# Rounding magnitudes by a curve on ScalarE, moved low parts and products, and transposes in TensorE's pauses

## The chip, the cores and the metric

The kernel runs on the 8 cores of one Trainium2 chip, in one launch. Each core has five engines with queues of their own: TensorE (PE in the profile; its weight loads are PEld), VectorE (DVE), ScalarE (ACT), GpSimd (POOL) and SyncE (SP, which here issues transfers). They meet at semaphores. The metric is the device time in microseconds (us) of the slowest core. It was 255.6 us before (median of three runs, 255.2 to 255.66).

## The reference

The input x is 4 sequences of 1024 tokens with 256 features. Three residual steps follow each other, each on a layer-normed x:

- a feed-forward at half weight, whose three matrix products (256 to 704 twice, gate and up, then 704 to 256) quantize both their operands to FP4 in blocks of 16: a block's scale is its largest magnitude over 6, and a value over its scale is rounded to 0, 0.5, 1, 1.5, 2, 3, 4 or 6, midpoints to the lower one. The hidden value is silu(gate) times up, and it is quantized too;
- a block with a Mamba-2 mixer (input projection to z, x, B, C and dt; a convolution of four taps; silu; the state recurrence; a gated norm; the output projection) and an MLP with gelu of 1024 hidden features;
- the same quantized feed-forward again, with the same weights.

```python
scale = max(max(|xb|) / 6, 1e-12);  idx = searchsorted(MID, |xb / scale|)
q = GRID[idx] * sign(xb) * scale
gate, y = fp4_linear(x, w_gate), fp4_linear(x, w_up)
h = silu(gate) * y;  return fp4_linear(h, w_down)
```

## The kernel before, in words

A core owns half a sequence, 512 tokens (4 tiles of 128), and computes the first feed-forward for all 8 tiles of its sequence, as the recurrence needs what comes before (the "prefix", 4 tiles). Every matrix product in full precision is made of three: an operand is split in a high part of reduced precision and the low rest, and high by high, low by high and high by low are added (`matmul3`, L304 to L306).

**Quantizing.** The trick for rounding to the FP4 grid is to add and subtract a number of the right size: the normalized value y gets a "magnitude" beside it, |y| times 2^22, written in bf16, at least 1.5 times 2^22 (the coarse steps grow with it). ScalarE makes it (`magnitude`, L330, one pass), VectorE raises it to the least step (`at_least_one_step`, L333), VectorE adds it to y (codes), and POOL subtracts it again and multiplies by the block's scale. For weights there are six jobs j of 128x768: `amax` (L386), `quantize` (the block's inverse and scale by `scales`, L320, L321, L324, and the product with the inverse, L399), `magnitude`, `codes` (L333, L407), POOL's L419 and L422, then TensorE turns the result (`turn_weights`, transposes by `turn`, L311), ScalarE copies the high part (L448), TensorE subtracts it, and ScalarE copies the low rest (L453, `rest_weights`). The normalized weights y_w of all jobs share one place. The same is done with each tile of x (L599 to L637 on VectorE, L535 and L537 on POOL) and of the hidden h (L581 `h_product`, L603, L623, L333, L647 on VectorE; L549 and L552 on POOL; turned by `turn_h`, split by L707 and L712 on ScalarE).

**The order.** There is no planner: the list PLAN names stages, and every engine runs its own part of each stage in the order of the list. `first_ffn k` is one step of a pipeline over tiles: hidden tile k - 1 is quantized, tile k goes through gate and up, tile k - 2 through down, and x of tile k + 2 is quantized. A step has slots (1 to 6) into which other stages are put. In the start stage, steps -4 to 1 stand between the six weight jobs. Around step 2 and later the low parts of the later matrices are made: `high n` is ScalarE's copy, `low n` the rest, by VectorE for 0 to 7 (L489; 4 to 7 are of the output projection) and by POOL for 8 to 15 (L496; the MLP's matrices). After tile 7's steps come the channels (`channel` is a product of the input projection for 128 features and its convolution on VectorE), dt (a logarithm worked out in small POOL operations), z, silu and the state.

**Queues.** SP issues the six weights' loads, with x tiles 0 and 1 between the second and third, and then the four later matrices. ScalarE issues the other three pairs of x tiles, after a wait for the second weight (L363). The exponent (two small operations on 8 columns, L1006 and L1008, whose results the mixer's decay uses) stands on VectorE after step 1.

Of the kernel before, what the change touches and what calls it, by code (L numbers as in the profile page):

```python
# [5 lines left out]
ALU = mybir.AluOpType  # L6
# [26 lines left out]
MAGIC = 2.0 ** 22  # L33
TIE_DOWN = 1.0 + 2.0 ** -21
# [70 lines left out]
def build(nc, x, ln1_w, ln1_b, ln2_w, ln2_b, in_w, conv_w, conv_b, dt_bias, a_log, d_param, norm_w,  # L105
          out_w, fc_w, fc_b, proj_w, proj_b, gate_w, up_w, down_w, carried, out):
    with ExitStack() as top:
# [12 lines left out]
        ident, minus_ident = sb("ident", [P, P]), sb("minus_ident", [P, P], F32R)  # L120
        neg_half, eps, first_use = sb("neg_half", [P, 1]), sb("eps", [P, 1]), sb("first_use", [P, 1])
# [129 lines left out]
        w_chains = [sem(f"w_chain{j}") for j in range(2)]  # L251
        w_abs_ready, w_codes_ready, w_code_ready, w_row_ready, w_turned_ready = (
# [65 lines left out]
        def scales(dve, ch, amax, inv, scale, used=None, sign=-1):  # L318
# [5 lines left out]
            dve.tensor_scalar(scale, amax, sign / 6.0, sign * SCALE_MIN, ALU.mult, ALU.min if sign < 0 else ALU.max)  # L324
# [41 lines left out]
        def load_quantized(sp):  # L366
            for j, (src, part, at) in enumerate(jobs):
                if j == 2:
                    load_x(sp, 0)
# [7 lines left out]
                if part == 1:  # L377
                    rest = F - SPLIT - rows
                    sp.dma_start(w[j][0:rest, rows // P * D:WIDTH], src[SPLIT + rows:F, :]).then_inc(w_in[j], 16)

        def amax_dve(dve, j):
            ch = Chain(dve, w_chains[j % 2], j // 2, 5)
# [6 lines left out]
        def quantize_dve(dve, j):  # L389
            ch = Chain(dve, w_chains[j % 2], j // 2, 5)  # L390
            ch.k = 1
            ch.last()

            def used():
                if j >= 3:
                    dve.wait_ge(w_row_ready, j - 2)

            scales(dve, ch, w_amax[j % 2], w_inv[j % 2], w_scale[j % 3][:, :], used, -1 if jobs[j][2] is None else 1)
# [1686 lines left out]
```

## Time and profile before

| | us |
|---|---|
| median of three runs | 255.6 |
| the profiled execution | 254.83 |
| span of its slowest core, core 1 | 253.1 |
| spans of the eight cores | 250.7 to 253.1 |
| mean granted clock of the cores | 0.973 to 0.986 |
| PE busy in core 1 | 206.6 (82%) |
| DVE busy | 193.1 (76%) |
| ACT busy | 151.8 (60%) |
| POOL busy | 143.4 (57%) |

The span runs from a core's first instruction to its last; the rest of the execution's time lies outside. All rows are of core 1 but where another is named. In a timeline each row is an instruction, with its start and length in us, its engine and line, and in brackets how long the engine was idle before and what it waited for; xN are instructions told as one. L numbers are lines of the kernel. The names of tiles are buffers', which several uses share (gu is a PSUM bank in which the weights' y_w lies at the start). The granted clock is a share of 2.4 GHz.

### The profile page before, as it was taken

To read this page: it belongs to the slowest core of one execution; us is meant where nothing else is said; L and a number is where in the kernel's file an instruction comes from. 1 tells how busy PE (TensorE), PEld (TensorE's weight loads), DVE (VectorE), ACT (ScalarE), POOL (GpSimd) and SP (SyncE) were. 2 spreads that over 40 slices of the span, in tenths; PEclk is the share of its full clock that TensorE was granted. 3 is DMA by queue.
4 is the path that set the end of the run, shared out by engine and by line. 5 is a ranking of instruction groups with operands and counts; after the bars stand their busy time and mean duration, and the time that the engine had idled before them with its cause. 6 is when DMAs were issued, how large, how long until landed. Compare 5 with 4: busy or idle time off the path is not lost.

```text
span 253.1 us, 3651 instructions; the slowest of 8 cores (250.7 to 253.1 us)
## 1 busy us (share of the span) xinstructions
PE 206.6 (82%) x1174; PEld 165.2 (65%) x1174; DVE 193.1 (76%) x419; ACT 151.8 (60%) x335; POOL 143.4 (57%) x206
## 2 busy tenths in 40 slices
PE   0043864969999999699888999999998997999984
PEld 0022653858888888587556646567698996777874
DVE  3699999996988969867779755766966467799861
ACT  2235465548777867759949778833475475644641
POOL 3176767775588685982786647746422313536640
PEclk9999997688999999889999999999999999999999
DMA  5999500000000000000000000000000000000011
GB/s 153 240 316 285 143 0 0 4 1 0 0 3 0 1 0 3 0 0 1 3 0 0 0 21 3 1 1 3 0 1 3 0 3 0 0 1 3 0 41 41
DMA packets 8050, 8.07 MB, mean 32 GB/s; under 512 B 2592, under 2 KB 7200, under 8 KB 8032
## 3 DMA queue, kind: packets, MB, share of 16 engines
q1 hardware_dynamic: 7216, 7.06, 9.7%
q10 hardware_dynamic: 816, 0.79, 1.2%
q8 instruction: 9, 0.15, 0.2%
q14 instruction: 9, 0.07, 0.1%
HBM read 7.19 MB, written 0.52 MB: 30 GB/s over the span
## 4 chain that ended last, share of the span: by engine, by line
PE 38%; DVE 28%; POOL 12%; ACT 12%; issue 5%; DMA 3%; SPq 1%; DVEq 0%; POOLq 0%; ACTq 0%
PE gu L304 6%; PE gu L306 5%; PE gu L305 5%; POOL hq L549 4%; POOL hq L552 4%; PE hT_ps L311 4%; DMA X<-in_L_attn_x 3%; PE hT_ps L1514 3%; DVE h_room L647 2%; DVE h_room L581 2%; PE gu L1504 2%; DVE w L407 2%; ACT h_magic L330 1%; ACT d_h L1680 1%; PE xd L304 1%
## 5 line engine op out<-in xcount | busy, mean ns | idle before, releaser
L304 PE MATMUL gu<-gu_hi,f_xT_hi 128*128 128x512 f32 (+1 forms) x72 | 30.6, 424 | 1.8 <-DVE w L407 0.7
L305 PE MATMUL gu<-gu_lo,f_xT_hi 128*128 128x512 f32 (+1 forms) x72 | 28.8, 400 | 0.0
L306 PE MATMUL gu<-gu_hi,f_xT_lo 128*128 128x512 f32 (+1 forms) x72 | 28.7, 399 | 0.0
L549 POOL TENSOR_TENSOR hq<-h_magic,h_room 128x704 f32<-128x704 bf16 (+1 forms) x12 | 18.5, 1545 | 12.3 <-DVE h_room L647 12.3
L535 POOL TENSOR_TENSOR xq<-x_magic,f_xn 128x256 f32<-128x256 bf16 x12 | 8.3, 690 | 22.3 <-DVE f_xn L637 22.3
L311 PE MATMUL gu<-ident,wq 128*128 128x128 f32 x24 | 5.3, 367 | 18.7 <-POOL wq L422 16.2
L304 PE MATMUL xd<-dn_hi,hT_hi 128*128 128x256 f32 x60 | 19.2, 320 | 1.4 <-ACT hT_lo L722 0.7
L304 PEld LDWEIGHTS gu<-gu_hi,f_xT_hi 128*128 128x128 f32 x72 | 14.7, 204 | 4.4 <-issue 0.9
L305 PE MATMUL xd<-dn_lo,hT_hi 128*128 128x256 f32 x60 | 17.4, 289 | 0.0
L306 PE MATMUL xd<-dn_hi,hT_lo 128*128 128x256 f32 x60 | 17.3, 289 | 0.0
L552 POOL TENSOR_TENSOR hq<-hq,scale 128x704 f32<-128x704 f32 (+1 forms) x12 | 16.2, 1350 | 0.9
L311 PEld LDWEIGHTS gu<-ident,wq 128*128 128x128 f32 x24 | 4.2, 194 | 19.2 <-issue 16.3
L306 PEld LDWEIGHTS gu<-gu_hi,f_xT_lo 128*128 128x128 f32 x72 | 14.6, 203 | 2.5
L305 PEld LDWEIGHTS gu<-gu_lo,f_xT_hi 128*128 128x128 f32 x72 | 14.8, 205 | 1.3
L419 POOL TENSOR_TENSOR wq<-w_magic,w 128x768 f32<-128x768 bf16 x6 | 9.9, 1654 | 7.6 <-DVE w L407 7.6
L311 PE MATMUL hT_ps<-ident,hq 128*128 128x128 f32 x56 | 9.9, 288 | 5.3 <-POOL hq L552 3.4
L330 ACT ACTIVATE w_magic<-gu 128x768 bf16<-128x768 f32 x6 | 4.9, 812 | 15.2 <-DVE gu L399 8.1
L304 PEld LDWEIGHTS xd<-dn_hi,hT_hi 128*128 128x128 f32 x60 | 12.0, 200 | 2.5 <-ACT hT_lo L722 1.6
L1689 DVE TENSOR_TENSOR d_h_lo<-d_h,d_h_hi 128x256 fp32r<-128x256 f32 x16 | 7.3, 460 | 6.8 <-ACT d_h_hi L1683 6.6
L581 DVE TENSOR_TENSOR h_room<-h_room,gu 128x704 f32<-128x704 f32 x12 | 10.5, 871 | 2.4 <-ACT h_room L664 2.4
L526 POOL TENSOR_TENSOR f_ve<-f_mv,eps 128x1 f32<-128x1 f32 x12 | 2.3, 190 | 17.5 <-DVE f_mv L574 17.5
L305 PEld LDWEIGHTS xd<-dn_lo,hT_hi 128*128 128x128 f32 x60 | 12.0, 201 | 0.0
(351 smaller groups left out, 768.5 us busy)
## 6 DMA issues: line engine op xcount, KB each, us to landing
in_raw<-in_L_attn_in_proj_w SPq DMA_DIRECT2D x1, 1160.0 KB, 13.2
fc_raw<-in_L_attn_fc_w SPq DMA_DIRECT2D x1, 1024.0 KB, 17.3
pj_raw<-in_L_attn_proj_w SPq DMA_DIRECT2D x1, 1024.0 KB, 19.3
X<-in_L_attn_x ACTq DMA_DIRECT2D x3, 256.0 KB, 13.3
w<-in_L_ffn_w_down SPq DMA_DIRECT2D x2, 352.0 KB, 9.1
out_raw<-in_L_attn_out_proj_w SPq DMA_DIRECT2D x1, 512.0 KB, 15.4
out_x<-X SPq DMA_DIRECT2D x4, 128.0 KB, 1.7
w<-in_L_ffn_w_gate SPq DMA_DIRECT2D x1, 384.0 KB, 4.0
```

What stands on the lines that cost most here:

```text
L304: pe.matmul(out, w_hi, m_hi, start=start, stop=False, skip_group_check=shared)
L305: pe.matmul(out, w_hi, m_lo, start=False, stop=False, skip_group_check=shared)
L306: return pe.matmul(out, w_lo, m_hi, start=False, stop=stop, skip_group_check=shared)
L311: m = pe.matmul(bank[:, n * P:(n + 1) * P], src, ident[:, :], is_transpose=True, start=(n == 0), stop=False, skip_group_check=True)
L330: return act.activation(magic, y, ACT.Abs, scale=MAGIC)
L419: pool.tensor_tensor(wq[j % 2][:, :], w_magic[j % 3][:, :], w[j][:, :], ALU.subtract)\
L535: pool.tensor_tensor(xq[:, par], x_magic[:, par], f_xn[:, par], ALU.subtract).then_inc(xcode_ready, 1)
L549: pool.tensor_tensor(hq[:, odd, cols], h_magic[:, odd, cols], h[:, odd, cols], ALU.subtract)\
L552: pool.tensor_tensor(blocks(hq[:, odd, cols], FP4_BLOCK), blocks(hq[:, odd, cols], FP4_BLOCK), spread(scale[:, odd, a // FP4_BLOCK:NBH], F ...
L581: dve.tensor_tensor(h[:, i % 2], g_act[:, i % 2], gu[i % 2][:, F:2 * F], ALU.mult).then_inc(gu_used, 1)
L1514: m = pe.matmul(yi[:, hd * HD:(hd + 1) * HD], mix[:, hd, :], dtx[:, hd, :], start=False, stop=(hd == NH - 1), skip_group_check=True)
L1689: dve.tensor_tensor(d_h_lo[:, q % RING, :], d_h[:, q % RING, :], d_h_hi[:, q % RING, :].bitcast(F32), ALU.subtract).then_inc(d_hlo_ready, 1)
```

## The change

What it does, in the order of the kernel:

1. The weights' magnitude, and that of the first three tiles of x (CURVED_X), is a smooth curve, a constant times y squared plus 1.2 times 2^22, in two passes of ScalarE: Square, a wait on its own semaphore, then Identity with a bias from memory. VectorE's floor is left out for these nine.
2. `quantize` is split in `inverse` and `normal`, and the stages at the start stand in another order: an inverse directly behind its maximum, a normal behind the codes of the weight before it, step -1 ahead of the third weight's turn and of magnitude 4, magnitude 3 ahead of rest_weights 1.
3. The loads of x tiles 2 to 7 go to SP: one pair ahead of the fourth weight, two pairs behind the last.
4. The scales of hidden tile 0 are written through a pattern of 15 by 4 (`uneven`).
5. The exponent moves from VectorE to POOL.
6. `keep_going` puts transposes of the identity, whose result nobody reads, into TensorE's queue: 14 ahead of the fifth weight's turn, 16 ahead of the turn of hidden tile 0, 12 ahead of that of tile 7, 5 ahead of the first turn of x in the second feed-forward, 6 ahead of the MLP's last product. The turn's wait for its data then stands behind them.
7. The low parts 4 to 7 (VectorE) move from steps 5 to 7 to behind the last own convolution; 8 to 11 (POOL) from ahead of step 8 to behind step 9, where 12 stands; 13 to where 14 and 15 stand.
8. The product z 1 moves next to z 0, ahead of dt of the own tiles; channel 4's product moves ahead of the second own convolution, its output stays behind pre_turn 0; z 2's product stands ahead of pre_turn 1.

```diff
+CURVE, LEAST = 0.18 ** 0.5 * 2.0 ** 11, 1.2 * MAGIC
+CURVED_X = 3
...
+        def keep_going(pe, bank, n):
+
+            for _ in range(n):
+                pe.matmul(bank[:, 0:P], ident[:, :], ident[:, :], is_transpose=True, start=True, stop=True)
...
+        def uneven(ap):
+
+            return ap.rearrange("p (a b) -> p a b", b=4)
...
-            dve.tensor_scalar(scale, amax, sign / 6.0, sign * SCALE_MIN, ALU.mult, ALU.min if sign < 0 else ALU.max)
+            dve.tensor_scalar(uneven(scale) if by_fives else scale, amax, sign / 6.0, sign * SCALE_MIN, ALU.mult,
+                              ALU.min if sign < 0 else ALU.max)
...
+        def curve(act, y, magic):
+
+            act.activation(magic, y, ACT.Square, scale=CURVE).then_inc(squared, 1)
+            act.wait_ge(squared, next(curves) + 1)
+            return act.activation(magic, magic, ACT.Identity, bias=least_step[:, 0:1])
...
+        def normal_dve(dve, j):
+            ch = Chain(dve, w_chains[j % 2], j // 2, 4)
+            ch.k = 3
+            ch.last()
+            if j > 0:
+                dve.wait_ge(w_codes_ready, j)
             ch.step(dve.tensor_tensor(blocks(y_w, FP4_BLOCK), blocks(w[j][:, :], FP4_BLOCK),
                                       spread(w_inv[j % 2], FP4_BLOCK), ALU.mult))
 
         def codes_dve(dve, j):
-            ch = Chain(dve, w_chains[j % 2], j // 2, 5)
-            ch.k = 4
             dve.wait_ge(w_abs_ready, j + 1)
-            ch.done(at_least_one_step(dve, w_magic[j % 3][:, :]))
             dve.tensor_tensor(w[j][:, :], w_magic[j % 3][:, :], y_w, ALU.add).then_inc(w_codes_ready, 1)
...
         def turn_weights_pe(pe, j):
+            if 2 * j == EARLY:
+                pe.wait_ge(w_lo_ready, EARLY - 1)
+                keep_going(pe, bank_of(EARLY + 1), 14)
             pe.wait_ge(w_row_ready, j + 1)
...
-                pe.wait_ge(hq_ready, i + 1)
                     if before(k - 3):
                         pe.wait_ge(hlo_ready, 2 * (k - 2))
                     elif i == 0:
 
                         pe.wait_ge(w_lo_ready, 2 * J)
+                        keep_going(pe, hT_ps, 16)
+                    if i == TILES - 1:
+                        keep_going(pe, hT_ps, 12)
+                    pe.wait_ge(hq_ready, i + 1)
...
-        PLAN = [("amax", 0), ("quantize", 0), ("magnitude", 0), ("first_ffn", -4), ("amax", 1), ("first_ffn", -3), ("codes", 0),
-                ("quantize", 1), ("magnitude", 1), ("amax", 2), ("turn_weights", 0), ("codes", 1), ("rest_weights", 0),
-                ("first_ffn", -2), ("quantize", 2), ("magnitude", 2), ("turn_first_x",), ("turn_weights", 1), ("amax", 3),
...
+        PLAN = [("amax", 0), ("inverse", 0), ("normal", 0), ("magnitude", 0), ("first_ffn", -4), ("amax", 1), ("inverse", 1),
+                ("first_ffn", -3), ("codes", 0), ("normal", 1), ("magnitude", 1), ("amax", 2), ("inverse", 2),
+                ("turn_weights", 0), ("codes", 1), ("rest_weights", 0),
+                ("first_ffn", -2, {6: [("normal", 2)]}), ("magnitude", 2), ("turn_first_x",), ("turn_weights", 1), ("amax", 3),
+                ("inverse", 3), ("codes", 2), ("normal", 3), ("magnitude", 3), ("rest_weights", 1), ("rest_first_x",),
+                ("first_gate_up", 0), ("amax", 4), ("inverse", 4), ("codes", 3),
+                ("first_ffn", -1, {6: [("normal", 4)]}), ("turn_weights", 2), ("magnitude", 4), ("rest_weights", 2),
+                ("amax", 5), ("inverse", 5), ("turn_weights", 3), ("first_gate_up", BANK), ("rest_weights", 3), ("codes", 4),
+                ("normal", 5), ("first_ffn", 0, {2: [("magnitude", 5)], 6: [("round", 5)]}), ("turn_weights", 4),
...
-        PLAN += [("low", n) for n in range(8, 12)]
...
-                 ("low", 12), ("low", 13),
+                 ("low", 8), ("low", 9), ("low", 10), ("low", 11), ("low", 12),
...
-                 ("dt_log", PREFIX), ("dt_rest", PREFIX), ("z_product", 0), ("high", 14), ("high", 15),
+                 ("dt_log", PREFIX), ("dt_rest", PREFIX), ("z_product", 0), ("z_product", 1), ("high", 14), ("high", 15),
...
-                 ("channel", OWN, 2), ("pre_sums",), ("channel_product", OWN, 3), ("z_product", 1), ("conv", OWN, 1), ("pre_scale",),
+                 ("channel", OWN, 2), ("pre_sums",), ("channel_product", OWN, 3), ("channel_product", OWN, 4), ("conv", OWN, 1), ("pre_scale",),
...
-                 ("conv", OWN, 4), ("silu", OWN, 2), ("pre_state", 2), ("pre_state", 3),
+                 ("conv", OWN, 4), ("silu", OWN, 2), ("low", 4), ("low", 5), ("low", 6), ("low", 7), ("pre_state", 2), ("pre_state", 3),
```

## Rows read from the trace of the kernel before

**Rows 1.** Engine time: length, PE, PEld, DVE, ACT, POOL (count), clock, DMA.
```profile
9.54:41.60 32.06, 16.31 (x62) 11.68 (x62) 29.92 (x68) 15.81 (x34) 21.52 (x22) 1.00 0.60 174
...
56.00:58.00 2.00, 2.00 (x7) 1.59 (x6) 1.97 (x7) 0.69 (x3) 0.00 (x0) 0.50 0.00 0
...
106.00:108.00 2.00, 1.85 (x9) 1.86 (x10) 1.93 (x5) 1.35 (x4) 2.00 (x3) 0.56 0.00 0
```

**Rows 2.** Groups of VectorE: line, operation, count, busy us, mean ns, idle before.
```profile
L333 DVE TENSOR_SCALAR w_magic<-w_magic 128x768 bf16<-128x768 bf16 x6 | 3.4, 561 | 0.1
...
L333 DVE TENSOR_SCALAR x_magic<-x_magic 128x256 bf16<-128x256 bf16 x4 | 2.2, 542 | 0.8 <-ACT x_magic L330 0.8
...
L324 DVE TENSOR_SCALAR scale<-amax 128x60 f32<-128x60 f32 x1 | 0.9, 929 | 0.0
...
L324 DVE TENSOR_SCALAR scale<-gu 128x60 f32<-128x60 f32 x1 | 0.2, 204 | 0.0
```

**Rows 3.** Groups of ScalarE, the first 60 us.
```profile
L330 ACT ACTIVATE w_magic<-gu 128x768 bf16<-128x768 f32 x6 | 4.9, 812 | 15.2 <-DVE gu L399 8.1 <-issue 7.1
...
L330 ACT ACTIVATE x_magic<-f_xn 128x256 bf16<-128x256 f32 x5 | 2.0, 409 | 0.7 <-DVE f_xn L619 0.7
...
L773 ACT ACTIVATE f_xn<-X,f_mv 128x256 f32<-128x256 f32 x5 | 2.5, 500 | 0.8 <-DVE f_mv L574 0.8
```

**Rows 4.** Timeline (start us, us, engine, line; idle before): ScalarE's first magnitude.
```profile
9.54 0.81 ACT L330 ACTIVATE w_magic<-gu 128x768 bf16<-128x768 f32 x1 [7.07 <-issue]
```

**Rows 5.** Timeline of the first two hidden tiles, by engine in order of time.
```profile
40.66 0.52 PE L311 MATMUL gu<-ident,wq 128*128 128x128 f32 x3 [2.50 <-DVE f_xn L619]
...
40.88 0.74 ACT L664 ACTIVATE h_room<-gu 128x704 f32<-128x704 f32 x1
...
42.71 0.85 DVE L581 TENSOR_TENSOR h_room<-h_room,gu 128x704 f32<-128x704 f32 x1
...
51.05 0.58 DVE L1006 TENSOR_SCALAR a_inf<-alog 128x8 f32<-128x8 f32 x1
...
51.67 1.45 DVE L1008 TENSOR_SCALAR alog<-alog 128x8 f32<-128x8 f32 x1
...
54.61 0.76 PE L311 MATMUL hT_ps<-ident,hq 128*128 128x128 f32 x4 [2.20 <-POOL hq L552]
...
59.89 0.35 DVE L333 TENSOR_SCALAR h_magic<-h_magic 128x704 bf16<-128x704 bf16 x1 [1.56 <-ACT h_magic L330]
...
61.23 1.55 POOL L549 TENSOR_TENSOR hq<-h_magic,h_room 128x704 f32<-128x704 bf16 x1 [1.45 <-DVE h_room L647]
...
69.38 1.54 POOL L549 TENSOR_TENSOR hq<-h_magic,h_room 128x704 f32<-128x704 bf16 x1 [0.50 <-DVE h_room L647]
```

**Rows 6.** Timeline around tiles 6 and 7.
```profile
99.28 2.16 DVE L489 SCALAR_TENSOR_TENSOR out_lo<-out_raw,norm_col,out_hi 128x256 fp32r<-128x256 f32 x2
...
99.51 0.76 ACT L664 ACTIVATE h_room<-gu 128x704 f32<-128x704 f32 x1 [0.46 <-PE gu L306]
...
102.66 5.05 POOL L496 TENSOR_TENSOR fc_lo<-fc_raw,fc_hi 128x512 fp32r<-128x512 f32 x4
...
106.15 0.65 PE L311 MATMUL hT_ps<-ident,hq 128*128 128x128 f32 x2 [1.56 <-ACT hT_lo L712]
...
111.60 0.60 PE L311 MATMUL hT_ps<-ident,hq 128*128 128x128 f32 x4
```

**Rows 7.** Core 3: the turn at the same place; engine time behind it.
```profile
104.51 0.44 PE L311 MATMUL hT_ps<-ident,hq 128*128 128x128 f32 x2 [1.55 <-ACT hT_lo L712]
...
106.00:108.00 2.00, 1.97 (x15) 1.72 (x15) 1.90 (x5) 1.80 (x4) 1.92 (x3) 1.00 0.00 0
```

**Rows 8.** Timeline of the convolution's stage: three waits.
```profile
120.00 0.19 POOL L1038 TENSOR_SCALAR ve<-mv 128x1 f32<-128x1 f32 x1 [4.78 <-DVE mv L1028]
...
139.50 0.66 PE L1334 MATMUL gu<-ident,xs_prefix 128*128 128x128 f32 x4 [1.42 <-ACT xs_prefix L1307]
...
151.22 0.74 DVE L1373 TENSOR_SCALAR H<-gu,carry 64x512 f32<-64x512 f32 x1 [2.44 <-PE gu L1367]
```

More of the change, by code:

```diff
@@ L64, with __init__ @@
 class Chain:
-    def __init__(self, eng, sem, turn, per):
-        self.eng, self.sem, self.start, self.per, self.k = eng, sem, turn * per, per, 0
+    def __init__(self, eng, sem, turn, per, start=None):
+        self.eng, self.sem, self.start, self.per, self.k = eng, sem, turn * per if start is None else start, per, 0
     def step(self, ins):
@@ L379, in load_quantized @@
                     sp.dma_start(w[j][0:rest, rows // P * D:WIDTH], src[SPLIT + rows:F, :]).then_inc(w_in[j], 16)
+            for q in range(2, TILES // 2):
+                load_x(sp, q)
         def amax_dve(dve, j):
-            ch = Chain(dve, w_chains[j % 2], j // 2, 5)
+            ch = Chain(dve, w_chains[j % 2], j // 2, 4)
             dve.wait_ge(w_in[j], 16 if jobs[j][2] is None or jobs[j][1] == 0 else 32)
@@ L614, in ffn_dve @@
                     dve.wait_ge(hq_ready, k - 2)
-                scales(dve, sch, largest[:, which], factor[:, which], scale[:, odd, which])
+                scales(dve, sch, largest[:, which], factor[:, which], scale[:, odd, which], by_fives=hi_ == 0)
                 sch.close()
@@ L1664, in mlp_pe @@
                 ft, ring = n - LAG, (q - LAG) % RING
+                if q == PAIRS * KFF + LAG - 1:
+                    keep_going(pe, hT_ps, 6)
                 pe.wait_ge(d_hlo_ready, q - LAG + 1)
@@ L1712, in build @@
                                        3: [("low", k - 3)] if k > 2 else [],
-                                       5: [("high", 3 * k - 6 + n) for n in range(3)] + ([("centre", k - 3)] if k > 2 else [])
-                                       + ([("low", 4)] if k == 5 else [])})]
-        PLAN += [("first_ffn", 6, {2: [("stats", 3), ("root", 0)], 3: [("low", 3)], 5: [("centre", 3), ("scale", 0), ("low", 5)]}),
+                                       5: [("high", 3 * k - 6 + n) for n in range(3)] + ([("centre", k - 3)] if k > 2 else [])})]
+        PLAN += [("first_ffn", 6, {2: [("stats", 3), ("root", 0)], 3: [("low", 3)], 5: [("centre", 3), ("scale", 0)]}),
                  ("first_ffn", 7, {2: [("stats", 4)], 4: [("centre", 4)],
-                                   5: [("low", 6), ("low", 7), ("m_turn", 0), ("m_affine", 0)]})]
-        PLAN += [("low", n) for n in range(8, 12)]
+                                   5: [("m_turn", 0), ("m_affine", 0)]})]
         PLAN += [("first_ffn", 8, {3: [("m_hi", 0), ("stats", 5), ("m_lo", 0)], 5: [("centre", 5), ("high", 12), ("high", 13)]}),
@@ L1821, in run @@
                             split_pool(pool, *n)
+                        elif what == "exponent":
+                            exponent_pool(pool)
                         elif what == "root":
@@ L1860, in run @@
                             amax_dve(dve, *n)
-                        elif what == "quantize":
-                            quantize_dve(dve, *n)
+                        elif what == "inverse":
+                            inverse_dve(dve, *n)
+                        elif what == "normal":
+                            normal_dve(dve, *n)
                         elif what in ("codes", "round"):
@@ L1868, in run @@
                             residual_dve(dve, n[0], down_banks[n[0] % 2])
-                        elif what == "exponent":
-                            exponent_dve(dve)
                         elif what in ("split", "low"):
@@ L1919, in _ @@
                 act.activation(minus_ident[:, :], ident[:, :], ACT.Copy, scale=-1.0).then_inc(id_ready, 1)
-                act.wait_ge(w_in[1], 32)
-                for q in range(1, TILES // 2):
-                    load_x(act, q)
                 def run(stages):
```

72 lines of the change are left out of this document (42 added, 30 removed).

## The prediction

> **What bounds the kernel now.** I first read the table of engine time by stretch, with VectorE's column. From 9.54 to 41.6 us VectorE is busy 29.92 of 32.06 us, while ScalarE works 15.81 [rows 1]: until the first hidden tile is there, VectorE sets the pace and ScalarE has room. The same table shows TensorE at a granted clock of 0.50 (1.2 of 2.4 GHz) in 56 to 58 us and 0.56 in 106 to 108, so matmuls there take up to twice as long; each stretch comes after an idle spell of TensorE.
>
> Second, the groups by line within VectorE show what its time goes to [rows 2]; third, the timeline by engine shows which wait ends last in each stage. After the first tile the loop repeats: POOL starts hq at 61.23 and 69.38, a period of 8.15 us [rows 5]. A tile's product, codes, POOL, turn, gate and up follow on each other in it. The change leaves that loop alone, so whatever time the start wins should pass through it. Later the pace is TensorE's, with short waits.
>
> **A. The start, to the codes of hidden tile 1.** Removed from VectorE: the six floors of weights, 3.4 us, and three of the first four of x, about 2.2 - 0.2 = 2.0 us; and 0.93 - 0.20 = 0.73 where the scales' write is split in fours [rows 2]; and the exponent's two operations, 0.58 and 1.45 [rows 5], which go to POOL, behind hq(0) and ahead of an xq that waits for VectorE anyway. The long ones among these are slow because they end with a POOL operation, so it is the wait that goes, not arithmetic. Together 3.4 + 2.0 + 2.0 + 0.7 = 8.1 us.
>
> Added on ScalarE: nine second passes. A weight pass takes 812 ns, an x pass 409 ns; an Identity with its bias from memory takes 500 ns on the same 128x256, so the bias costs about 0.09 us [rows 3]. Six times 0.90 plus three times 0.50 is 6.9 us; with about 0.1 for each wait on its own semaphore (from no row; I take the gap between two dependent operations) 7.8 us. ScalarE's queue stands behind each wait, so its copies of turned weights stand there too. For a weight, normal to codes now wants 0.81 + 0.10 + 0.90 = 1.8 us where it wanted 0.81. The new order puts the next maximum (0.95) and its inverse (0.75) between, 1.7 us; so VectorE waits some 0.1 to 0.3 us for each, unless ScalarE is held.
>
> The three X loads leave ScalarE's queue. Its first magnitude starts at 9.54 after 7.07 us put down to issuing [rows 4]; I count some 2 us of lead. SP issues them instead: one pair of tiles ahead of the fourth weight, whose maximum stands far back in VectorE's queue, two behind the last, ahead of the projection's matrix that ScalarE splits only from tile 1's end on.
>
> VectorE alone would thus be done 8 us sooner, but h_product(0) needs silu(0), which ends at 40.88 + 0.74 = 41.62, against a product that starts at 42.71 [rows 5]. Silu(0) stands behind gate and up, copies and, now, more ScalarE work. First gate and up I place 1.4 us later than now, as rest_weights 1 moves behind a longer magnitude 3; in return tile 1's x no longer stands behind the third weight's copies. I let the two cancel and leave silu(0) where it is: h_product(0) comes 1.05 us earlier. From there to h_product(1) 0.73 and 2.03 us go, and some 0.1 of contention: -3.9 at h_product(1), which follows the exponent's end at 53.12. At hq(0), which needs only the codes ahead of the exponent, it is 1.05 + 0.73 + 0.4 (POOL is less in the way) = -2.2.
>
> The turn of hq(0) at 54.61 comes after 2.20 us of TensorE idle, and then runs at the low clock until past 58; the subtract for hT_lo is late by it, and h_magic(1) leaves VectorE idle 1.56 us before 59.89 [rows 5]. Sixteen added transposes stand in that idle spell. A turn of four takes 0.60 us at full clock with its pipeline's tail [rows 6]; I take 0.11 for each further one, and sixteen are 1.8. If the clock holds, the 3 us or so of low clock from 54.9 on, in which TensorE is always busy at 0.50 [rows 1], are halved: 1.4 to 1.6 us. So A = -2.2 - 1.5 = **-3.7 us**. Its ends: -2.3 if silu(0) is 1.4 late, -5.5 if silu(0) also moves up.
>
> Fourteen transposes ahead of the fifth weights' turn fill the 2.50 us idle before 40.66 [rows 5]; their row is ready no earlier, so 1.5 us there is covered, and costs at most 0.6 if the row comes 1.9 early.
>
> A rule speaks against this. The Trainium skill ("TensorE: Matmul & The Clock Gate", Part 4: PE-mode transpose) says that a transpose does not count as a busy TensorE in the same way and that the full clock does not engage for it. No row isolates it, as every turn here stands beside matmuls. By that rule the clock term of A is nothing; it is the second rival below.
>
> **B. Tiles 5 to 7.** Low parts 6 and 7 of the output projection hold VectorE from 99.28 to 101.36, while silu(7) is done at 99.51 + 0.76 = 100.27 [rows 6]: some 1.06 us on the path, gone. Low 4 and 5 stretched POOL's hq by about 0.2. Low 8 to 11 hold POOL 5.05 us from 102.66, and hq(7) starts behind them [rows 6]. But turn(7) at 111.60 is TensorE's own queue, which has had no wait since 106.15 [rows 6]. So TensorE's start there counts: hT_lo(6) is 1.1 to 1.25 us earlier, and its idle spell of 1.56 shrinks to about 0.5. Core 3 had the same 1.55 us and kept its clock [rows 7], so a shorter spell should keep it more often; if it does, 1.6 us more. Against that stand twelve transposes ahead of turn(7), where TensorE comes at 111.6 - 1.25 = 110.35, or at 108.7 if its clock holds, and hq(7), until now at 102.66 + 5.05 + 3.0 = 110.7, about 2 us earlier, at 108.7: all 1.3 us land on the path. Sum: from 1.3 - 1.25 = 0 to -1.6. As the slowest of eight cores sets the time and one low clock suffices, I take the middle, **B = -0.9**.
>
> Low 8 to 12 now follow tile 9 on POOL: five of 1.27 instead of two, 3.8 us more, in 4.78 us of idle before 120.00 [rows 8]. Nothing, with 1 us to spare; beyond that it delays the last tile's root and all after it. Low 13 takes 1.27 of such idle later, just enough.
>
> **C. Convolution.** TensorE waits 1.42 us for silu before 139.50, then does channel 4's product, 1.4 us [rows 8]. The new order puts z 1 into the earlier wait ahead of dt and channel 4 into this one. Its bank is free when the second own convolution ends, about 2 us before, so it fits. From 139.5 to 148 TensorE is full, so 1.4 us go. Low 4 to 7 (4 x 0.5 = 2 us) fall into VectorE's idle of 2.44 us before 151.22 [rows 8], which shrinks as TensorE comes earlier: I charge 0.2. **C = -1.2**, ends -1.4 and 0.
>
> **D. Second feed-forward.** Five transposes before its first turn fall into a wait. Six before the last projection add 6 x 0.11 = 0.7 to a full queue, part of which later short waits give back: **D = +0.3**, ends 0 and +0.7.
>
> Sum: -3.7 - 0.9 - 1.2 + 0.3 = -5.5 us. The profiled execution took 254.83 us (span 253.1, 1.7 outside) and would take 249.3; it lies 0.8 under the median of 255.6, and by that the next median is **250.1 us**.
>
> **Rivals.** First, ScalarE becomes the bound: silu(0) is late by the 1.4 of first gate and up, and a further 1 is lost as codes wait. For: its queue is in order and nine waits block it. Against: 15.81 of 32.06 us busy, 24 with the addition. A = -1.3, sum -3.1: **252.5**.
>
> Second, the transposes run at the clock they find and don't lift it. Then the low clock stays in the first stage and the fillers take 0.21 each. TensorE came to turn(0) at 54.61 - 2.20 = 52.4 and comes 1 earlier; sixteen take it to 54.8, where it was 54.61: A = +0.2 and no clock gain. Twelve more in B at 0.21 are 2.5 less 1.25, +1.2; D +0.7, C -1.2. Sum +0.9: **256.5**, slower. It decides from the point where TensorE comes to a filled wait less than the fillers' length before its data. The Trainium skill's rule above leads here. Against: the spells of rows 5 are filled whole.
>
> Third, the clock at tile 1 stays high but the start's win meets something fixed later, and only B to D remain, with a little: **254**. The steady period speaks against it.
>
> **How the numbers follow.** Forecast 250.1, own range 248 to 251.7: 0.56. ScalarE: 0.18. Fillers slow: 0.10. Win absorbed: 0.07. More than forecast (silu moves up, both dips gone; 247): 0.09. About 0.2% can be told from no change here. Slower by more: the second rival and a tail of the others, 0.11; within: 0.05; faster: 0.84. Range 247.2 to 254.5: below it half of the last case, above it the second rival and part of the third.
>
> **What would show it.** VectorE without any wait on ScalarE over 0.3 us before 42, h_product(0) near 41.6 (from 42.71), h_product(1) near 49.3; full clock in 52 to 56 and matmul pitch 0.23; hq(1) near 57.5 instead of 61.23; no low parts before turn(7) on POOL; no break before 139 except a short one; H's first update near 145.4 instead of 151.22. Wrong, if silu(0) starts after 42, if the clock column still shows 0.50 after a filled spell, or if the period of hq is no longer 8.15.

## The result, and the profile after

The changed kernel takes 250.6 us (median of four runs, 250.25 to 251.08) where the kernel before took 255.4 beside it (255.15 to 255.66): a ratio of 0.983 [0.981, 0.985], so 4.4 us faster by the ratio and 4.8 by the medians. The prediction said 250.1, in a range of 247.2 to 254.5. The execution that was profiled took 250.93 us (before 254.83); its slowest core is now core 2 with a span of 249.2, and the eight cores lie between 247.3 and 249.2. Four of them show a mean granted clock of 1.000, the other four (2, 3, 4 and 6) one of 0.992 or 0.993.

The table of engine time by stretch on core 2; its columns are those of [rows 1]:

```profile
9.54:41.60 32.06, 18.63 (x77) 14.29 (x78) 26.00 (x62) 20.75 (x41) 21.56 (x23) 0.95 0.58 175
34.00:36.00 2.00, 2.00 (x6) 1.59 (x6) 1.78 (x5) 0.48 (x2) 1.89 (x2) 0.50 0.00 0
56.00:58.00 2.00, 2.00 (x17) 1.96 (x16) 1.18 (x3) 1.98 (x5) 1.45 (x2) 1.00 0.00 0
106.00:108.00 2.00, 2.00 (x18) 1.83 (x17) 0.87 (x4) 1.17 (x2) 1.39 (x4) 1.00 0.04 12
```

Against [rows 1], VectorE's busy time at the start falls from 29.92 to 26.00 us and ScalarE's rises from 15.81 to 20.75. The low clock is gone from 56 to 58 and 106 to 108, and has come up at a new place, 34 to 36. It is gone from a third place as well, which the prediction did not name: in the kernel before, all eight cores lose their clock behind the wait of 2.50 us [rows 5]. A stretch of core 1 of the kernel before:

```profile
44.00:46.00 2.00, 2.00 (x8) 1.62 (x6) 1.97 (x3) 0.50 (x2) 1.92 (x3) 0.50 0.00 0
```

It cost nothing between h_product(0) and hq(0): that step takes 8.86 or 8.87 us on each of the eight cores, whether the low clock ended near 43 us (core 6) or near 48 (core 1). The groups by line that answer to [rows 3], columns as there:

```profile
L350 ACT ACTIVATE w_magic<-gu 128x768 bf16<-128x768 f32 x6 | 4.9, 810 | 6.9 <-DVE gu L435 6.9
...
L352 ACT ACTIVATE w_magic<-w_magic,least_step 128x768 bf16<-128x768 bf16 x6 | 5.6, 935 | 0.2
...
L352 ACT ACTIVATE x_magic<-x_magic,least_step 128x256 bf16<-128x256 bf16 x3 | 1.5, 508 | 0.1
```

The second passes cost about what was worked out (0.935 against 0.90, 0.508 against 0.50). The timeline of the first two tiles on core 2, which answers to [rows 4, 5], with the two writes of scales from [rows 2]:

```profile
7.62 0.81 ACT L350 ACTIVATE w_magic<-gu 128x768 bf16<-128x768 f32 x1 [5.14 <-DVE gu L435]
...
31.18 0.82 ACT L350 ACTIVATE w_magic<-gu 128x768 bf16<-128x768 f32 x1
32.03 0.94 ACT L352 ACTIVATE w_magic<-w_magic,least_step 128x768 bf16<-128x768 bf16 x1
32.87 0.85 ACT L489 ACTIVATE gu_lo<-gu 128x384 fp32r<-128x384 f32 x2
...
33.39 0.75 PE L315 MATMUL gu<-ident,wq 128*128 128x128 f32 x3 [1.27 <-ACT gu_lo L489]
...
39.75 0.95 DVE L440 TENSOR_TENSOR w<-w_magic,gu 128x768 f32<-128x768 bf16 x1 [2.62 <-ACT w_magic L352]
...
41.51 0.89 DVE L617 TENSOR_TENSOR h_room<-h_room,gu 128x704 f32<-128x704 f32 x1
...
44.46 1.54 POOL L455 TENSOR_TENSOR wq<-wq,w_scale 128x768 f32<-128x768 f32 x1
...
45.12 0.93 DVE L337 TENSOR_SCALAR scale<-amax 128x60 f32<-128x60 f32 x1
...
50.94 1.97 PE L322 MATMUL hT_ps<-ident 128*128 128x128 f32 x16 [0.24 <-ACT dn_lo L489]
...
51.78 1.38 POOL L588 TENSOR_TENSOR hq<-hq,scale 128x704 f32<-128x704 f32 x1
...
52.61 0.20 DVE L337 TENSOR_SCALAR scale<-gu 128x60 f32<-128x60 f32 x1
...
53.22 0.66 PE L315 MATMUL hT_ps<-ident,hq 128*128 128x128 f32 x4 [0.30 <-POOL hq L588]
...
56.93 0.34 DVE L359 TENSOR_SCALAR h_magic<-h_magic 128x704 bf16<-128x704 bf16 x1 [0.79 <-ACT h_magic L344]
...
58.27 1.54 POOL L585 TENSOR_TENSOR hq<-h_magic,h_room 128x704 f32<-128x704 bf16 x1 [0.52 <-DVE h_room L684]
...
66.46 1.56 POOL L585 TENSOR_TENSOR hq<-h_magic,h_room 128x704 f32<-128x704 bf16 x1 [0.52 <-DVE h_room L684]
```

Three things are to be seen. The sixteen transposes (50.94) fill TensorE's spell: its wait before turn(0) is 0.24 and 0.30 us where it was 2.20 [rows 5], and the clock behind it is full. And ScalarE has become somebody whom others wait for: the copy gu_lo stands behind both passes of magnitude 4 (31.18, 32.03), TensorE waits 1.27 us for it at 33.39, and its low clock follows from there; VectorE waits 2.62 us for the last weight's second pass at 39.75. The wait between the two passes, for which 0.1 us had been taken, is 0.03 (31.18 + 0.82 against 32.03). Third, the scales' write at 45.12 takes 0.93 us as before: the pattern of 15 by 4 did nothing for it. The write that takes 0.20 us (52.61) also runs beside a POOL multiplication (51.78 to 53.16); what differs is that it reads its maxima from the PSUM bank gu, the slow one from amax in SBUF, a difference that no run changes alone. So a busy POOL is not enough to make this write slow, though the prediction's reading of [rows 2] named nothing else.

The chain of waits of the changed kernel goes through three of these passes on its way (start, length, what):

```profile
24.96 0.93 ACT w_magic L352
...
32.03 0.94 ACT w_magic L352
...
38.78 0.94 ACT w_magic L352
...
106.71 1.31 PE hT_ps L322 x12
```

Its last line is the price of the twelve transposes ahead of turn(7). Later, on the same core, for [rows 6, 8]:

```profile
106.55 1.47 PE L322 MATMUL hT_ps<-ident 128*128 128x128 f32 x12
...
107.86 0.60 PE L315 MATMUL hT_ps<-ident,hq 128*128 128x128 f32 x4
...
116.08 0.19 POOL L1083 TENSOR_SCALAR ve<-mv 128x1 f32<-128x1 f32 x1 [2.17 <-DVE mv L1073]
...
128.01 1.20 DVE L1264 TENSOR_TENSOR xs_own<-xs_own,halo_sum 128x3 f32<-128x3 f32 x1 [0.28 <-ACT xs_own L1251]
...
134.26 0.50 PE L308 MATMUL gu<-o_xT_hi,in_hi 128*128 128x512 f32 x1 [0.98 <-DVE xs_own L1271]
...
139.68 0.63 PE L1379 MATMUL gu<-ident,xs_prefix 128*128 128x128 f32 x4 [0.89 <-ACT decay L1390]
...
144.87 3.04 DVE L525 SCALAR_TENSOR_TENSOR out_lo<-out_raw,norm_col,out_hi 128x256 fp32r<-128x256 f32 x4
...
147.84 0.73 DVE L1418 TENSOR_SCALAR H<-gu,carry 64x512 f32<-64x512 f32 x1
```

Core 2 in both kernels, start times in us, shows where the time went; the last column is how far the changed kernel is ahead:

| point | before | after | ahead |
|---|---|---|---|
| h_product(0), VectorE | 42.56 | 41.51 | 1.05 |
| hq(0), POOL | 51.43 | 50.17 | 1.26 |
| hq(1), POOL | 61.10 | 58.27 | 2.83 |
| hq(4), POOL | 85.51 | 82.84 | 2.67 |
| turn(7), TensorE | 111.42 | 107.86 | 3.56 |
| dt of the own tiles, TensorE | 127.97 | 124.22 | 3.75 |
| last pre_state, TensorE | 149.99 | 145.81 | 4.18 |
| end of the span | 252.9 | 249.2 | 3.7 |

### The profile page after: what moved, and what is told of

Read it like the earlier page. It is cut to its first block, busy times and chain, and to the rows that moved or that the text cites. A ratio compares the mean times of both kernels' runs of the same rounds, so it can differ in the third digit from the quotient of the medians.

```text
span 249.2 us, 3763 instructions; the slowest of 8 cores (247.3 to 249.2 us)
## 1 busy us (share of the span) xinstructions
PE 207.8 (83%) x1227; PEld 167.1 (67%) x1227; DVE 187.9 (75%) x408; ACT 158.1 (63%) x344; POOL 143.4 (58%) x209
## 4 chain that ended last, share of the span: by engine, by line
PE 48%; DVE 18%; ACT 14%; POOL 11%; issue 4%; DMA 3%; SPq 1%; DVEq 0%; POOLq 0%; ACTq 0%
PE gu L308 7%; PE gu L310 7%; PE gu L309 7%; POOL hq L585 4%; PE hT_ps L315 4%; POOL hq L588 3%; PE hT_ps L1559 3%; DMA X<-in_L_attn_x 3%; PE gu L315 2%; DVE xs_own L1271 2%; DVE h_room L684 2%; PE xd L308 2%; PE gu L1549 2%; PE xd L310 2%; PE xd L309 2%
## 5 line engine op out<-in xcount | busy, mean ns | idle before, releaser
L308 PE MATMUL gu<-gu_hi,f_xT_hi 128*128 128x512 f32 (+1 forms) x72 | 29.5, 409 | 2.2 <-ACT f_xT_lo L709 1.7
L309 PE MATMUL gu<-gu_lo,f_xT_hi 128*128 128x512 f32 (+1 forms) x72 | 28.0, 389 | 0.0
L310 PE MATMUL gu<-gu_hi,f_xT_lo 128*128 128x512 f32 (+1 forms) x72 | 28.0, 389 | 0.0
L585 POOL TENSOR_TENSOR hq<-h_magic,h_room 128x704 f32<-128x704 bf16 (+1 forms) x12 | 18.0, 1503 | 15.5 <-DVE h_room L684 15.5
L308 PE MATMUL xd<-dn_hi,hT_hi 128*128 128x256 f32 x60 | 18.4, 307 | 1.4 <-ACT hT_lo L759 0.7
L308 PEld LDWEIGHTS gu<-gu_hi,f_xT_hi 128*128 128x128 f32 x72 | 14.1, 195 | 4.4 <-ACT f_xT_lo L709 2.1
L309 PEld LDWEIGHTS gu<-gu_lo,f_xT_hi 128*128 128x128 f32 x72 | 14.2, 197 | 1.3
L308 PEld LDWEIGHTS xd<-dn_hi,hT_hi 128*128 128x128 f32 x60 | 11.3, 188 | 2.4 <-ACT hT_lo L759 1.6
L1271 DVE SCALAR_TENSOR_TENSOR xs_own<-gu,taps,xs_own 128x511 f32<-128x511 f32 (+2 forms) x15 | 11.2, 749 | 0.5
L1271 DVE SCALAR_TENSOR_TENSOR xs_prefix<-gu,taps,xs_prefix 128x511 f32<-128x511 f32 (+2 forms) x15 | 11.2, 746 | 0.4
```

The source lines that it names most:

```text
L308: pe.matmul(out, w_hi, m_hi, start=start, stop=False, skip_group_check=shared)
L309: pe.matmul(out, w_hi, m_lo, start=False, stop=False, skip_group_check=shared)
L310: return pe.matmul(out, w_lo, m_hi, start=False, stop=stop, skip_group_check=shared)
L585: pool.tensor_tensor(hq[:, odd, cols], h_magic[:, odd, cols], h[:, odd, cols], ALU.subtract)\
L1271: ins = dve.scalar_tensor_tensor(xs[g][:, ct, back:GT], bank[:, 0:GT - back], taps[:, ct, k:k + 1], xs[g][:, ct, back:GT], ALU.mult, ALU.add)
```

## The experiments

Each ran against the kernel before on its own chip, in five rounds; the changed kernel's own ratio is 0.983 [0.981, 0.985], and 0.004 of it is 1 us.

**No transposes.** All five calls go.

```diff
-                        keep_going(pe, hT_ps, 16)
...
-                    if i == TILES - 1:
-                        keep_going(pe, hT_ps, 12)
```

> The changed kernel (250.6 us) without any of the 53 added transposes. If they hold TensorE's clock: the granted clock falls to 0.50 again behind the idle spell ahead of the turn of hidden tile 0 (2.2 us in the changed kernel's order), so hq(1) on POOL comes 1.4 us later than in the changed kernel (59.7 instead of 58.3 on the slowest core); against that, 1.3 us of transposes ahead of turn(7) and 0.6 ahead of the MLP's last product go. About 250.4 us in all, and a clock column with 0.50 in it. Rival, after the skill's rule that transposes do not count for the clock: the low clock was gone for another reason (shorter spells), it stays gone, hq(1) stays at 58.3, and the 1.9 us of transposes are simply saved: 248.7 us.

Measured: 252.5 us, 0.990 [0.987, 0.993]. All eight cores lose their clock between 48 and 56 us, and six of them again in 102 to 108. That is 2 us more than expected: the two slowest, cores 3 and 7, lose it a third time, at 32 to 38. Engine time and TensorE's timeline on core 3:

```profile
54.00:56.00 2.00, 2.00 (x6) 1.55 (x6) 0.33 (x2) 1.14 (x3) 0.57 (x1) 0.50 0.03 8
...
106.00:108.00 2.00, 2.00 (x12) 2.00 (x11) 0.19 (x1) 1.44 (x4) 1.47 (x2) 0.50 0.00 0
```

```profile
53.29 0.63 PE L315 MATMUL hT_ps<-ident,hq 128*128 128x128 f32 x4 [2.61 <-POOL hq L587]
...
103.75 0.44 PE L315 MATMUL hT_ps<-ident,hq 128*128 128x128 f32 x2 [0.69 <-ACT hT_lo L748]
```

So the transposes hold the clock, and all 53 together win 0.0073 of 255, 1.9 us net of what they cost. The second rival falls. The sixteen's spell shows it best over all traces: without transposes in it (this run, the kernel before, and the kernel before with only its x loads moved) 22 of 24 cores lose their clock between 48 and 58 us; with the sixteen (the changed kernel and the ten other runs) none of 88 does.

The fourteen have no such effect to show. Without them no core falls between 38 and 47 us, and TensorE's wait of 2.50 us [rows 5] does not come back: in its place the eight cores have one of 0.65 to 0.67. The low clock at 40 to 48 us went with the rest of the change, not with the transposes.

**Only the 14 and the 16 kept.**

> The changed kernel with only the 14 transposes ahead of the fifth weight's turn and the 16 ahead of turn(0); the 12 ahead of turn(7), the 5 and the 6 of the second feed-forward are left out. If those 23 only lie on a full TensorE queue, as the trace of the changed kernel shows (1.31 us at 106.55 with hq(7) done at 106.0; 0.58 us at 210.44): 1.8 us less, 248.8 us, with no stretch of low clock. Rival: the 12 keep the clock up behind the two spells of 0.69 us at tile 6, and the clock falls to 0.50 in 107 to 110 us: 1.3 saved and 1.6 lost, 250.3 us or more.

Measured: 250.5, 0.981 [0.977, 0.984], no worse than all five, but not the 248.8 expected; no core falls behind tile 6, as the rival had it. The five cores without a low clock until 244 have spans of 245.5 to 246.5; the four such cores of the changed kernel had 247.3 to 248.5. The difference of 2.0 between their means is about what the other transposes cost in the changed kernel: 1.31 (107.86 less 106.55) plus 0.58 (the six ahead of the MLP's last product, 210.44 to 211.02). It doesn't show in the time, as the slowest core, core 7, is one that lost its clock twice, at 34 to 38 and here:

```profile
208.00:210.00 2.00, 1.53 (x8) 1.47 (x8) 1.33 (x7) 1.24 (x4) 0.00 (x0) 0.66 0.00 0
210.00:212.00 2.00, 2.00 (x10) 1.90 (x10) 0.91 (x3) 1.44 (x2) 1.19 (x2) 0.50 0.00 0
```

Its TensorE had waited 0.82, 0.41 and 0.47 us ahead of 208.53.

**The exponent back on VectorE** (its stage out of POOL's list and into VectorE's).

> The changed kernel with the exponent's two operations back on VectorE behind step 1. What I think now: h_product(1) comes about 2 us later, but VectorE is idle 1.10 and 0.79 us between it and the codes of tile 1, and those codes wait for ScalarE behind TensorE's turn of tile 0; so at most 0.2 us: 250.6 to 250.9. Rival: VectorE's time up to h_product(1) is the path, and 1.5 to 2 us come back: 252.3.

Measured: 251.2, 0.984 [0.981, 0.987]: the intervals overlap. On core 1 the step from hq(0) to hq(1) becomes 8.29 us where it was 8.11: 0.18 us, not the 2.03 of busy time that left VectorE.

**The curve undone, the new order kept.**

```diff
-CURVED_X = 3
+CURVED_X = 0
...
             dve.wait_ge(w_abs_ready, j + 1)
+            ch.done(at_least_one_step(dve, w_magic[j % 3][:, :]))
...
-            curve(act, y_w, w_magic[j % 3][:, :])
+            magnitude(act, y_w, w_magic[j % 3][:, :])
```

> The changed kernel in its new order, but with the magnitude as one pass of ScalarE and the floor on VectorE for all weights and x tiles (curve undone). Theory: the start is bound by ScalarE and TensorE in the changed kernel (VectorE idles 4.6 us before h_product(0), 2.62 of them ahead of the codes of the last weight), so 5.3 us more on VectorE mostly fill idle time and ScalarE's second magnitude passes go: h_product(0) between 40.5 and 42, 250.0 to 251.2 us. Rival: VectorE is the bound again as before the change and h_product(0) moves to about 43: 252.3 us.

Measured: 251.3, 0.985 [0.982, 0.989], not told apart from the changed kernel. VectorE's floors are back, six of 0.54 us, and its waits for ScalarE of 0.8 and 2.62 us are gone; engine time of the start on core 4:

```profile
9.54:41.60 32.06, 19.71 (x87) 15.00 (x88) 30.19 (x72) 16.22 (x37) 23.25 (x25) 1.00 0.64 169
```

VectorE is as full as in [rows 1], and yet h_product(0) starts at 39.16 to 40.48 over the cores, in the changed kernel at 39.65 to 41.51. The means are 39.91 and 40.59 us. What the curve took from VectorE, it spent on waiting for ScalarE.

**Low part 13 back ahead of the halo.**

> The changed kernel with low part 13 back beside 12, behind step 9. In the changed kernel POOL's three low parts (125.44 to 129.20 on the slowest core) hold a three-column operation of VectorE for 1.20 us at 128.01, so the first own convolution starts 1 us late and TensorE waits 0.34 and 0.98 us for the convolutions. Theory: the hold goes, VectorE's convolutions come 1.1 us earlier, and up to 0.8 us reach the end: 249.8 to 250.4. Rival: the waits are made up by ScalarE's decay later (TensorE waits 0.89 us for it at 139.7) and nothing is gained: 250.6; or six low parts no longer fit POOL's idle time ahead of the last tile's root, and it is slower: 251.

Measured: 251.1, 0.982 [0.980, 0.984]: the same. VectorE's and TensorE's timeline of core 2:

```profile
126.28 0.16 DVE L1264 TENSOR_TENSOR xs_own<-xs_own,halo_sum 128x3 f32<-128x3 f32 x1 [0.28 <-ACT xs_own L1251]
...
131.72 0.50 PE L308 MATMUL gu<-o_xT_hi,in_hi 128*128 128x512 f32 x1 [0.69 <-DVE xs_own L1271]
...
133.86 0.66 PE L1379 MATMUL gu<-ident,xs_prefix 128*128 128x128 f32 x4 [0.48 <-ACT xs_prefix L1352]
```

The small addition that POOL's low parts had held to 1.20 us takes 0.16 again, but channel 4 still waits for its convolution, and TensorE for silu behind it.

**Low parts 8 to 11 back ahead of step 8.**

> The changed kernel with low parts 8 to 11 back ahead of step 8 on POOL. Theory: hq(7) comes at 107.7 to 108 as POOL is held 5.05 us from about 99.5, turn(7) stands at 106.55 with twelve transposes to 107.86, so hq(7) ready at about 107.5 to 109 would cost 0 to 1 us at most: 250.6 to 251.6. Rival: the move did the whole gain of this stage, and 1.5 us or more come back: 252.1.

Measured: 251.5, 0.983 [0.981, 0.985]: the same. On the slowest core hq(7) now ends at 107.85, while the twelve transposes ahead of its turn run until 108.17; the move is covered by them.

**The z products and channel 4 back.**

> The changed kernel with z 1, channel 4 and z 2 in their old places. My prediction put 1.2 us on their move. The trace of the changed kernel shows new waits in this stage (0.34 and 0.98 us for convolutions, 0.89 for decay), and the last of its products ends 0.5 us earlier than the shift that comes in: so I now expect 0.3 to 0.8 us more, 250.9 to 251.4. Rival: the full 1.2 to 1.4: 251.9.

Measured: 252.2, 0.986 [0.984, 0.988], 0.8 us by the ratio, with intervals that overlap a little. On core 2 dt to the last pre_state is 22.10 us (changed kernel 21.59, before 22.02): the moves are worth 0.5 us there.

**The x loads back on ScalarE's queue.**

> The changed kernel with x tiles 2 to 7 loaded by ScalarE's queue again. ScalarE's first curve starts 1.9 us later (9.5 instead of 7.6), the first weight's codes with it, from 11.3 to about 11.9; x tile 0 lands 0.9 us later. Theory: VectorE's first codes are late by 0.7 us and later stages are bound by TensorE and ScalarE, so 0.5 to 1 us more: 251.1 to 251.6. Rival: idle time of VectorE (4.6 us before h_product(0)) takes it up: 250.6.

Measured: 252.4, 0.987 [0.984, 0.989], 1.0 us by the ratio, with intervals that overlap a little. On core 2 ScalarE's first magnitude is at 10.50 (kernel before 10.36, changed kernel 7.62), and a later pair of x comes late:

```profile
20.96 0.43 DVE L665 BATCH_NORM_STATS2 f_stats<-X 128x6 f32<-128x256 f32 x1 [2.05 <-DMA X<-in_L_attn_x]
```

The changed kernel does the same instruction at 17.80 without a wait.

**Another order on ScalarE**: the copies ahead of magnitude 4, magnitude 5 ahead of the next copies.

```diff
-("turn_weights", 2), ("magnitude", 4), ("rest_weights", 2),
+("turn_weights", 2), ("rest_weights", 2), ("magnitude", 4),
...
-("first_gate_up", BANK), ("rest_weights", 3), ("codes", 4),
+("first_gate_up", BANK), ("magnitude", 5), ("rest_weights", 3), ("codes", 4),
```

> The changed kernel with two stages of ScalarE in another order: the copies of rest_weights 2 ahead of magnitude 4, and magnitude 5 ahead of rest_weights 3. In the changed kernel TensorE waits 1.27 us at 32.1 for a copy that stands behind magnitude 4, four of eight cores fall to 0.50 in 32 to 37 us behind that, and VectorE waits 2.62 us for the last weight's magnitude, whose two passes stand behind copies that wait for TensorE. Theory: ScalarE's order binds the start, so the wait at 32 goes, no core falls to 0.50 there, codes(5) come 2 us earlier and h_product(0) at about 39.3 on every core (now 39.65 to 41.5): 249.0 us. Rival: magnitude 4 comes 0.9 us later and the codes of weight 4 with it, and rest_weights 3 behind magnitude 5 delays gate and up: no gain, 250.6.

Measured: 254.2, 0.994 [0.992, 0.996], 2.8 us slower than the changed kernel. The wait of 1.27 at 33 is gone, but magnitude 5 waits for its data and holds the copy behind it. TensorE on core 7, and engine time behind it:

```profile
39.34 0.58 PE L325 MATMUL xd<-f_xT_hi,minus_ident 128*128 128x256 f32 x1 [3.51 <-ACT f_xT_hi L729]
```

```profile
40.00:42.00 2.00, 2.00 (x8) 1.90 (x8) 0.52 (x2) 1.28 (x4) 0.27 (x1) 0.50 0.00 0
```

All eight cores lose their clock between 36 and 42. A theory of mine, that this order frees the start, fell.

**Ten transposes in the wait at 32**, ahead of the turn that waits for gu_lo.

> The changed kernel with ten more transposes, in TensorE's wait at 32.1 us (ahead of the second turn of the fourth weight), in the half of a bank that is free there. Theory: the fillers hold the clock, no core falls to 0.50 in 32 to 37 us, h_product(0) at 39.6 to 40.6 on all cores instead of up to 41.5, and the slowest core gains 0.7 to 1: 249.8 us. Rival: the low clock in 32 to 37 comes from the earlier idle time of the start, or transposes don't hold the clock: dips on some cores as now, 250.6.

Measured: 251.4, 0.983 [0.980, 0.985]. No core falls at 32 to 37 any more, and h_product(0) is at 38.58 to 40.67. Yet the slowest core gains nothing: cores 0 and 6 now fall behind two waits of 0.69 us in tile 6, which costs each of them 1.5 us up to turn(7). Here core 6:

```profile
99.98 0.50 PE L325 MATMUL hT_ps<-hT_hi,minus_ident 128*128 128x512 f32 x1 [0.69 <-ACT hT_hi L746]
...
101.16 0.44 PE L315 MATMUL hT_ps<-ident,hq 128*128 128x128 f32 x2 [0.69 <-ACT hT_lo L751]
```

```profile
104.00:106.00 2.00, 2.00 (x9) 1.81 (x9) 0.66 (x2) 0.66 (x2) 0.95 (x1) 0.50 0.04 8
```

**Transposes only where TensorE idles.** The ten at 32 stay; the twelve ahead of turn(7) become five in each of those two waits; the six ahead of the MLP's last product move two products earlier, into the wait of 0.82 us at 206.

```diff
-                    if i == TILES - 1:
-                        keep_going(pe, hT_ps, 12)
...
+                    if base == 0 and i == TILES - 2:
+                        keep_going(pe, banks[2], 5)
                     pe.wait_ge(hhi_ready, 2 * i + 1)
...
-                if q == PAIRS * KFF + LAG - 1:
+                if q == PAIRS * KFF + LAG - 3:
                     keep_going(pe, hT_ps, 6)
```

> The changed kernel with its transposes put only where TensorE is idle: the 14 and the 16 stay, ten more stand in the wait at 32 us, the 12 ahead of turn(7) go and five each stand in the two waits of 0.69 us of tile 6 (a free bank), and the 6 of the MLP stand ahead of the product before the wait of 0.82 us at 206.5 and not on the full queue behind it. Theory: no core falls to 0.50 at 32 to 37, 102 to 108 or 208 to 212 us, and 1.3 + 0.6 us of transposes no longer lie on the path: slowest span about 247, ratio to the kernel before about 0.974 (changed kernel 0.983), faster than both. Rival: a low clock behind a spell is only moved to the next one, as the slowest core shows in the runs with fewer and with more transposes, and the ratio stays at 0.98.

Measured: 248.5 us (248.46 to 249.54), **0.974 [0.971, 0.977]**: 2.2 us faster than the changed kernel, and the best of all. No core loses its clock before 244, and the spans are 245.4 to 246.8; in all five executions the mean clock of every core is 0.998 to 1.000. Which of the moved transposes were needed for that was not run one by one. TensorE on core 0, the slowest, and engine time:

```profile
32.54 1.25 PE L322 MATMUL xd<-ident 128*128 128x128 f32 x10
...
100.21 0.71 PE L322 MATMUL gu<-ident 128*128 128x128 f32 x5
...
204.08 0.82 PE L322 MATMUL hT_ps<-ident 128*128 128x128 f32 x6
205.06 0.39 PE L308 MATMUL gu<-pj_hi,d_h_hi 128*128 128x256 f32 x1 [0.16 <-DVE d_h_lo L1740]
```

```profile
34.00:36.00 2.00, 2.00 (x12) 1.66 (x10) 1.78 (x5) 0.80 (x3) 1.67 (x1) 1.00 0.00 0
...
208.00:210.00 2.00, 2.00 (x15) 1.82 (x14) 1.48 (x5) 1.76 (x3) 0.48 (x1) 1.00 0.00 0
```

**The kernel before with only the x loads moved.**

> The kernel before with one part of the change alone: x tiles 2 to 7 are loaded by SyncE's queue in the new places and not by ScalarE's. Putting them back into the changed kernel cost about 1 us. Theory: x tile 0 lands 0.9 us earlier and VectorE, which is never idle behind it in the kernel before, does all of the start that much earlier: h_product(0) at 41.2 to 41.9 instead of 41 to 42.8, 254.5 us. Rival: it is of use only together with the new order: 255.4.

Measured: 254.9 (12 runs), 0.997 [0.995, 0.999]: this edit alone is worth 0.8 us, in agreement with the 1.0 that its undoing cost. The run also prices the low clock behind 54 us without any transposes: cores 2 and 4 happen to keep their clock there, and from hq(0) to hq(1) they take 8.30 us, where the six that lose it take 9.40 to 10.02.

## Why the prediction was right, and where it was wrong

The size came out, by fewer steps than it was built on. By the profiled executions the change won 3.9 us (254.83 to 250.93), not 5.5. That is 1.6 short; the median is only 0.5 from the predicted one because the profiled execution of after lies 0.3 above its median, where that of before had lain 0.8 below: that much of the closeness is luck. Undone one at a time, the transposes are worth 1.9 us, the x loads 1.0 and the moved products 0.8; the curve, the exponent, low part 13 and low parts 8 to 11 are worth nothing that the times can tell. The new order of the start and the move of low parts 4 to 7 were not undone by themselves.

**A, the start: -3.7 predicted, -2.8 on the slowest core.** The term of the clock held: from hq(0) to hq(1) the changed kernel takes 8.10 us on core 2 where it took 9.67, 1.57 less against 1.5 predicted, and without the transposes it takes 9.3 to 10.1 over the cores. The exponent is 0.18 of that. The Trainium skill ("TensorE: Matmul & The Clock Gate", Part 4: PE-mode transpose) says that a transpose does not count as a busy TensorE in the same way and that the full clock does not engage for it. The runs, with transposes of an f32 identity, differ from it: with the 53 transposes and nothing else changed, no core loses its clock between 48 and 56 us, where without them all eight do, and the kernel's ratio is 0.983 instead of 0.990; the measurement decides.

The step from h_product(0) to hq(0) failed: -1.13 predicted (0.73 for the scales' split write, 0.4 for POOL being less in the way), -0.21 measured on core 2 and on core 1 alike. The scales' write still takes 0.93 (45.12 to 46.05), and ends with POOL's multiplication beside it (44.46 to 46.00). The 0.21 is the scaling of the maxima ahead of it, 0.97 us instead of 1.21, which in both kernels ends with a POOL multiplication too; with the curve undone it takes 1.21 again and the step 8.86 to 8.88.

h_product(0) itself came at 41.51 on core 2, as forecast (41.6), but not for the reasons given. Waits of VectorE on ScalarE were put at 0.1 to 0.3 us; four of them come to 4.47 before 41 us (0.77, 0.28, 0.80, 2.62). I had forgotten that magnitude 4, twice as long now, stands ahead of the copies for the third weight: TensorE waits 1.27 us there, and on cores 2, 3, 4 and 6 the clock falls. On core 1, which keeps it, h_product(0) is at 40.46 instead of 42.71, and A there is -4.0. So part of the first rival came true, ScalarE as the bound, beside the forecast's own clock gain. The 8.1 us that leave VectorE were the wrong thing to count: with the floors back h_product(0) is no later, on the mean even 0.7 earlier. What brings it forward is the x loads (0.7 to 0.9 us at h_product(0) on the mean of the cores) and the new order of the stages. The order was not run alone; an estimate is 1.4 to 1.5 us, as h_product(0) lies at a mean of 42.18 before and of 39.91 with the order and the loads but without the curve.

**B: -0.9 predicted, -0.7 measured** (from 2.83 ahead at hq(1) to 3.56 at turn(7)). In this 0.16 is lost up to hq(4), as the period of hq is 8.19 now and not 8.15, one of the prediction's signs of being wrong (its cause was not sought); from hq(4) on it is -0.89. That this is the predicted middle is luck: the low clock of 106 to 108 is gone on every core, and for that the prediction's own sum gave -1.6. The step from hq(4) to turn(7), in us over the cores, shows which term was off:

| kernel | cores that keep their clock | cores that lose it |
|---|---|---|
| before | 25.10, 25.14 | 25.65 to 25.95 |
| without transposes | 23.72 | 25.18 to 25.20 |
| changed | 24.99 to 25.03 | none |
| ten transposes added at 32 | 25.00 to 25.03 | 26.49, 26.51 |

With the clock held and no transposes the stage is 1.4 us shorter than before (25.1 to 23.7), where 1.25 was worked out for the moved low parts; the twelve transposes land on the path with 1.31, as told. The clock was worth 0.5 to 0.8 in the kernel before, not 1.6. Nor do the twelve earn their cost: where the clock falls in this stage (from 102 us on in the run with ten at 32), it does so before they start. Without any transposes six cores fall here, though the low parts are moved there too; in the changed kernel, and with the 14 and 16 alone, none does. Why is open, since the same two waits of 0.69 us stand there in all three. POOL's five low parts behind tile 9 fit, with 2.17 us to spare at 116.08 (1 predicted).

**C: -1.2 predicted, -0.4 measured** (from 3.75 to 4.18). The wait of 1.42 us is filled, but two others take its place: 0.98 ahead of channel 4's product and 0.89 ahead of a later turn, for the decay. "About 2 us before, so it fits" was the wrong step: the second own convolution, which frees the bank, ends 0.98 after TensorE has come, not 2 before. The low parts 4 to 7 take 3.04 us, not 2, and H's first update starts at 147.84, later than the 145.4 forecast; TensorE's next use of H is at 150.12, so this cost nothing.

**D: +0.3 predicted, about +0.5 measured** (4.18 ahead falls to 3.7 at the end): the six transposes cost 0.58 on a full queue.

**The rivals.** The second (transposes don't hold the clock) is refuted by the first experiment; the third (the win is absorbed) by the table, where of 2.83 us won at hq(1) 2.67 are still there at hq(4). The first is half true.

## What to carry to other kernels

An engine's freed microseconds are worth what the engine that takes the work can give: before moving a pass, list what stands behind it in the receiving queue and who waits for that. Filler matmuls pay where the engine idles anyway and cost their full length where it doesn't; place them by the rows of waits of the changed kernel, not of the old one (the fourteen were placed by a wait that the change removed), and on all cores. With several cores the time is that of the unluckiest, so an edit that cures one fall of the clock may show nothing until the last fall is cured.

## What the hardware showed that I had not expected

The fall of TensorE's granted clock behind one and the same wait comes on some cores and not on others: behind 1.27 us at 33 on four of eight in the changed kernel, behind two waits of 0.69 in tile 6 on six cores without transposes, on two with ten of them at 32 and with the other order on ScalarE, on one with the curve undone, and on none in the changed kernel, where the same two waits stand. Even short spells (0.82, 0.41 and 0.47 us close together) were followed by 0.50 on a core.

Transposes whose result nobody reads hold the clock, at 0.11 us each at full clock (1.31 us for twelve).

A VectorE operation of 128x60 that reads from SBUF takes 0.93 us and ends with the POOL multiplication beside it, whether it writes in one run or as 15 by 4; reading from a PSUM bank it takes 0.20 us beside a POOL multiplication too.
